# VectorE's order of work in the last stage of a graph network kernel: statistics before reciprocals

## The chip, the cores and the metric

One core of a Trainium2 chip. The metric is the device time of one execution in microseconds (us); the kernel before takes 2547.6 us, the median of 3 runs (2546.84 to 2548.98).

## What is computed

`x` has 50,000 rows of 128 float32 features, and there are 12,500 edges, each with a source row, a destination row (sorted) and 128 attributes. Cut to what matters:

```
x1 = layernorm(x + gnn0(x))                  # three layers, then a linear map of all of them
x2 = layernorm(x1 + x1 @ W.T + segment_sum((x1 @ W.T)[src], dst))
layernorm(v) = (v - mean(v)) / sqrt(var(v) + 1e-5)    # over the 128 features
```

The change lies in the last line, the last stage. The kernel computes it in two parts. The rows that no edge ends in need `layernorm(x1 + x1 @ W.T)`. The rows in which edges end need the sum over those edges as well. The weights are centred beforehand, so that the product has a mean of zero and only the variance is left to be found.

## The kernel before, in words

**Groups.** The 50,000 rows are 98 groups of 512 (128 partitions by R = 4 rows). A group is loaded by one 256 KB transfer and stored by another. For each group `g` of the last stage TensorE transposes it (`transpose_x2`, L1083), ScalarE copies the transposed tile out of PSUM (`copy_x2T`, L1232), TensorE multiplies it by the weights (`convolve`, L1097, 4 products of 128x128, written as 8 passes), VectorE takes the statistics of each of the four rows (`o_stats`, L854, four instructions) and aggregates them (`o_aggregate`, L861, four), ScalarE takes the square root (`root`, L1201, one 128x4 instruction), VectorE the reciprocal (`o_rstd`, L866, one 128x4 instruction) and ScalarE scales the four rows into the output buffer (`normalize_out`, L1246, four instructions). SyncE then stores it.

**Tiles.** The 12,500 edges are 98 tiles of 128. For each tile GpSimd gathers the source rows (L488), TensorE adds up those with the same destination (`sum_tile`, L986), VectorE carries a sum on to the next tile where a destination goes on there (`inject`, L695) and adds the destination's own row (`w_add`, L882). TensorE transposes that (`transpose_w`, L1103), ScalarE copies it (`copy_wT`, L1255), TensorE multiplies it by the weights (`convolve_tile`, L1108), VectorE adds the row (`e_add`, L886), ScalarE squares and adds up (`square_edges`, L1261), and every seven tiles there is one root (L1266) and one reciprocal (L891). VectorE scales the tile (`e_normalize`, L895), and GpSimd scatters it over the stored output (L557), when all output groups that its chunk of seven tiles touches have been stored.

**Order.** It is written out by hand, by `final_steps()`: step `g` of 100 names two tile steps, `a = 2 (g - 6)` and `b = a + 1`. In tile step `t` the parts stand at fixed lags. VectorE takes `e_add(t-5)`, `inject(t+1)`, `w_add(t)`, `e_normalize(t-15)`; TensorE takes `sum_tile(t)`, `convolve_tile(t-4)`, `transpose_w(t-2)`; ScalarE takes `copy_wT(t-2)`, `square_edges(t-6)`. A step on each engine, each in its own queue that is worked off in order:

- VectorE: `o_rstd(g-2)`, tile step a, (alone: `normalize_part(g-2)`), `o_stats(g-1)`, tile step b, `o_aggregate(g-1)`.
- ScalarE: `copy_x2T(g+1)`, tile step a, `normalize_out(g-2)`, tile step b, `root(g-1)`.
- TensorE: tile step a, `convolve(g)`, tile step b, `transpose_x2(g+2)`.
- SyncE: `load_x2(g+4)`, then `store_out(g-2)`.

The tiles fill steps 6 to about 57, the scaling of the last ones goes on to step 62. From group 63 on (`alone(g)` is true, L90 to L92) the tiles are over. VectorE then scales the last of a group's four rows itself (`normalize_part`, L873) and ScalarE waits for it before it scales the other three.

**Waits around the change.** `convolve(g)` writes the one of three PSUM banks that group g - 3 had, and waits until `normalize_out(g-3)` is done. There is one PSUM bank for the products of the tiles, so that `convolve_tile(t-4)` waits for `e_add(t-5)`, and one for their transposes. `o_stats` waits for `convolve`, `o_rstd` for `root`, `normalize_part` for `o_rstd`, `inject(t+1)` for `sum_tile(t)`. The squares, the copies and the root of ScalarE share one queue.

Of the kernel before, what the change touches and what calls it, by code (L numbers as in the profile page):

```python
# [88 lines left out]
def final_steps():  # L89

    for g in range(GROUPS + 2):
        yield g, 2 * (g - OPEN), 2 * (g - OPEN) + 1  # L92


def alone(g):

    return 2 * (g - OPEN) >= TILES + 2 * TILE_LAG


def gnn_kernel(nc, x, src, dst, edge_attr, eps, W1, b1, gamma, beta, W2, b2, lin_w, lin_b, Wc, out):  # L100
# [16 lines left out]
    with ExitStack() as ctx:  # L117
# [448 lines left out]
        def _(dve):  # L566
# [117 lines left out]
            def inject(l, t):  # L684

                c = CHUNK_OF[t]
                u = t - STARTS[c]
                dve.wait_ge(tile_sum, l * TILES + t)
                if l < LAYERS:
                    dve.wait_ge(msg_up, l * NSC + c + 1)  # L690
                    total, rows = psS[(t - 1) % 3], ea[(l * NSC + c) % RING]
                else:
                    dve.wait_ge(x2_src[c % RING_X2], 16 * x2_tiles(c))
                    total, rows = psW[(t - 1) % 2], got_x2[c % RING_X2]
                dve.scalar_tensor_tensor(rows[0:1, u, :], total[0:1, 0:D], cont[:, t:t + 1], rows[0:1, u, :],  # L695
                                         ALU.mult, ALU.add).then_inc(inj_up, 1)
# [153 lines left out]
            def o_stats(g):  # L850
                k = g % 2
                dve.wait_ge(o_mm, g + 1)
                for r in range(R):
                    last = dve.bn_stats(ystat[k][:, r, :], psO[g % 3][:, r * D:(r + 1) * D])  # L854
                last.then_inc(o_stat, 1)

            def o_aggregate(g):
                k = g % 2
                dve.wait_ge(o_stat, g + 1)
                for r in range(R):  # L860
                    last = dve.bn_aggr(ymv[k][:, r, :], ystat[k][:, r, :])  # L861
                last.then_inc(o_var, 1)

            def o_rstd(g):
                dve.wait_ge(o_std, g + 1)
                dve.reciprocal(ystd[g % 3][:, :], ystd[g % 3][:, :]).then_inc(o_rec, 1)  # L866

            def normalize_part(g):

                r = R - 1  # L870
                dve.wait_ge(o_rec, g + 1)
                dve.wait_ge(o_stored[g % OS], 16 * (g // OS))
                dve.tensor_scalar(o_out[g % OS][:, r, :], psO[g % 3][:, r * D:(r + 1) * D], ystd[g % 3][:, r:r + 1], None,  # L873
                                  ALU.mult).then_inc(o_part, 1)

            def w_add(t):

                c = t // CT
                dve.wait_ge(tile_sum, LAYERS * TILES + t + 1)
                dve.wait_ge(dst_in[c % 2], 16 * CT * (LAYERS * (CHUNKS // 2) + dst_rank(LAYERS, c) + 1))  # L880
                dve.wait_ge(w_T, t - TS + 1 if t >= TS else 0)
                dve.tensor_tensor(w_rows[t % TS][:, :], psW[t % 2][:, 0:D], hd[:, t, :], ALU.add).then_inc(w_up, 1)  # L882

            def e_add(t):
                dve.wait_ge(e_mm, t + 1)
                dve.tensor_tensor(hd[:, t, :], psE[:, 0:D], hd[:, t, :], ALU.add).then_inc(e_up, 1)  # L886

            def e_reciprocal(c):
                tiles = slice(c * CT, (c + 1) * CT)
                dve.wait_ge(e_std, c + 1)  # L890
                dve.reciprocal(e_rstd[:, tiles], e_rstd[:, tiles]).then_inc(e_rec, 1)  # L891

            def e_normalize(t):
                dve.wait_ge(e_rec, t // CT + 1)
                dve.tensor_scalar(hd[:, t, :], hd[:, t, :], e_rstd[:, t:t + 1], None, ALU.mult).then_inc(e_out, 1)  # L895

            def tile_step(t):
                if 0 <= t - 5 < TILES:
                    e_add(t - 5)
                if 0 <= t < TILES - 1:  # L900
                    inject(LAYERS, t + 1)
                if 0 <= t < TILES:
                    w_add(t)
                c, u = divmod(t - 8, CT)
                if 0 <= c < CHUNKS and u == CT - 1:
                    e_reciprocal(c)
                if 0 <= t - 15 < TILES:
                    e_normalize(t - 15)

            for g, a, b in final_steps():  # L910
                if g >= 2:
                    o_rstd(g - 2)
                tile_step(a)
                if g >= 2 and alone(g - 2):
                    normalize_part(g - 2)
                if 1 <= g <= GROUPS:
                    o_stats(g - 1)
                tile_step(b)
                if 1 <= g <= GROUPS:
                    o_aggregate(g - 1)  # L920

        @block.tensor
        def _(pe):
# [389 lines left out]
```

## Time and profile before

| | |
|---|---|
| median of 3 runs | 2547.6 us (2546.84 to 2548.98) |
| the profiled execution, its own time | 2546.07 us |
| its span | 2544.1 us |
| busy in the span: TensorE, VectorE, ScalarE, GpSimd | 91%, 47%, 50%, 48% |
| mean granted TensorE clock | 0.971 |
| last stage: first `o_stats` to the end of the span | 2230.0 to 2544.1 us |
| HBM traffic, mean over the span | 240 GB/s |

The profile is one execution on the core. The shares are means over stages with different limits; the last stage is the last eighth of the span. Time of an engine in which it did nothing is put down to what ended it. In a line of the timeline, "[0.36 <-ACT ystd L1201]" says that the engine sat idle for 0.36 us before that instruction and that ScalarE's instruction of line 1201 ended the wait. Instructions of a group overlap a little, so the distance from start to start is shorter than the duration. One transfer, wait or semaphore instruction costs no busy time.

### The profile page before, as it was taken

Reading aid. Unit: us, or ns where it says so; the run is one execution under the profiler, and the core shown is the slowest. Engines: PE = TensorE matmul, PEld = TensorE weight load, DVE = VectorE, ACT = ScalarE, POOL = GpSimd, SP = SyncE. Lnnn points to the kernel's source line nnn. Section 1 sums busy time; section 2 is a strip of 40 time slices with the busy share of each in tenths; the row PEclk is TensorE's granted clock in tenths of the full one; section 3 lists DMA queues with packets and bytes.
Section 4 is the critical chain, followed back from the end, with each engine's and each line's share of the span. In section 5 each row is a group of like instructions: output and inputs, shape, how many; then the busy total and the mean of one; then the engine's idle time right before and its main releaser. Section 6 shows DMA issues by size and latency. Waiting matters only on the chain.

```text
span 2544.1 us, 46165 instructions
## 1 busy us (share of the span) xinstructions
PE 2320.2 (91%) x13171; PEld 1682.2 (66%) x13171; DVE 1188.2 (47%) x4449; ACT 1271.8 (50%) x2880; POOL 1228.3 (48%) x1195
## 2 busy tenths in 40 slices
PE   6989979999997999999998898999999999977774
PEld 6989945555555985555554896666666666667763
DVE  5766633333333552333332553444444444468875
ACT  2333336666662336666664233444444444368884
POOL 6877567333225777615222777720142121177672
PEclk9999979999998999999999998999999999989998
DMA  7989948777777867878777884766666666566584
GB/s 238 312 304 330 320 145 287 269 263 271 263 258 240 264 201 239 285 250 280 270 251 246 265 266 158 237 216 198 209 222 208 211 203 210 187 198 196 177 271 162
DMA packets 363938, 609.35 MB, mean 240 GB/s; under 512 B 54443, under 2 KB 94606, under 8 KB 363690
## 3 DMA queue, kind: packets, MB, share of 16 engines
q1 hardware_dynamic: 326058, 534.29, 62.8%
q0 software_dynamic: 37632, 72.11, 9.7%
q8 instruction: 111, 1.82, 0.3%
q14 instruction: 137, 1.12, 0.1%
HBM read 328.73 MB, written 282.50 MB: 240 GB/s over the span
## 4 chain that ended last, share of the span: by engine, by line
PE 66%; DVE 7%; POOL 7%; issue 7%; DMA 5%; ACT 4%; SPq 2%; POOLq 0%; DVEq 0%; ACTq 0%
PE ps L1024 18%; PE ps L1018 17%; PE ps L1043 8%; PE ps L1010 5%; PE ps L941 5%; DMA z<-z_rows 4%; PE ps L1032 3%; POOL got L479 3%; POOL hd L509 2%; PE ps L986 2%; PE ps L966 2%; PE ps L1108 1%; PE ps L1097 1%; PE ps L991 1%; DVE ystat L854 1%
## 5 line engine op out<-in xcount | busy, mean ns | idle before, releaser
L509 POOL DMA_INDIRECT hd<-z_rows,dst_i x294 | 293.3, 998 | 954.8 <-DMA z_rows<-z_new 863.7
L1018 PE MATMUL ps<-zT,w 128*128 128x512 f32 x1176 | 561.9, 601 | 4.3 <-ACT zT L1162 4.3
L1024 PE MATMUL ps<-vT,w 128*128 128x512 f32 x1176 | 553.3, 593 | 0.0
L1173 ACT ACTIVATE vT<-ps,bn_bias,bn_scale 128x512 f32<-128x512 f32 x588 | 457.0, 777 | 55.6 <-PE ps L1018 16.8
L764 DVE COPY row<-ps 128x512 f32<-128x512 f32 x196 | 135.5, 691 | 606.6 <-PE ps L1032 603.7
L1018 PEld LDWEIGHTS ps<-zT,w 128*128 128x128 f32 x1176 | 225.4, 192 | 287.7 <-issue 280.9
L517 POOL DMA_INDIRECT z_rows<-hd,put_i x294 | 288.7, 982 | 116.5 <-issue 83.2
L941 PE MATMUL ps<-xg 128*128 128x128 f32 (+1 forms) x2352 | 321.0, 282 | 23.3 <-DMA xg<-h_rows 23.3
L941 PEld LDWEIGHTS ps<-xg 128*128 128x128 f32 (+1 forms) x2352 | 296.9, 198 | 24.4 <-DMA xg<-h_rows 24.4
L1024 PEld LDWEIGHTS ps<-vT,w 128*128 128x128 f32 x1176 | 200.7, 191 | 140.5 <-issue 140.5
L1010 PEld LDWEIGHTS ps<-ident,z 128*128 128x128 f32 x1176 | 146.4, 143 | 186.0 <-issue 123.9
L1191 ACT ACTIVATE hT<-ps,b_c 128x512 f32<-128x512 f32 x194 | 133.3, 687 | 261.6 <-PE ps L1024 261.6
L479 POOL DMA_INDIRECT got<-h_rows,src_i x196 | 225.3, 1150 | 59.7 <-issue 59.1
L1189 ACT ACTIVATE hT<-ps,b_c 128x512 f32<-128x512 f32 x98 | 67.3, 687 | 355.6 <-PE ps L1024 355.6
L695 DVE SCALAR_TENSOR_TENSOR ea<-ps,cont,ea 1x128 f32<-1x128 f32 x336 | 113.6, 338 | 213.7 <-PE ps L986 168.4
L1010 PE MATMUL ps<-ident,z 128*128 128x128 f32 x1176 | 181.1, 277 | 21.0 <-DMA z<-z_rows 20.1
L1156 ACT ACTIVATE tot<-ps,rep_c 128x128 f32<-128x128 f32 x294 | 107.3, 365 | 180.7 <-DVE ea L695 166.3
L771 DVE RECIPROCAL ystd<-ystd 128x4 f32<-128x4 f32 x98 | 17.4, 178 | 351.8 <-ACT ystd L1201 351.8
L1162 ACT COPY zT<-ps 128x512 f32<-128x512 f32 x294 | 169.4, 576 | 18.7 <-PE ps L1010 18.4
L986 PE MATMUL ps<-ea,eq 128*128 128x128 f32 x678 | 137.5, 285 | 29.7 <-DVE ea L695 28.1
L1043 PE MATMUL ps<-lin,got 128*128 128x128 f32 x784 | 151.8, 275 | 1.6 <-ACT hT L1189 1.6
L1043 PE MATMUL ps<-lin,hT 128*128 128x128 f32 x784 | 151.6, 275 | 0.0
(170 smaller groups left out, 3815.4 us busy)
## 6 DMA issues: line engine op xcount, KB each, us to landing
z<-z_rows SPq DMA_DIRECT2D x392, 256.0 KB
z_rows<-z_new SPq DMA_DIRECT2D x344, 256.0 KB, 4.1
h_cols<-hT SPq DMA_DIRECT2D x196, 256.0 KB
h_rows<-row SPq DMA_DIRECT2D x196, 256.0 KB, 2.8
xg<-h_rows SPq DMA_DIRECT2D x196, 256.0 KB
got<-h_cols SPq DMA_DIRECT2D x98, 256.0 KB, 2.7
ea<-h_cols SPq DMA_DIRECT2D x98, 256.0 KB, 3.1
xg<-y_rows SPq DMA_DIRECT2D x98, 256.0 KB, 4.0
```

The source lines that it names most:

```text
L479: pool.indirect_dma_start(got[k][:, u, :], None, rows, bass.IndirectOffsetOnAxis(src_i[:, t:t + 1], 0), bounds_check=rows.shape[0] - 1, oo ...
L509: pool.indirect_dma_start(hd[:, t, :], None, rows, bass.IndirectOffsetOnAxis(dst_i[:, t:t + 1], 0), bounds_check=rows.shape[0] - 1, oob_is ...
L517: pool.indirect_dma_start(Z_flat, bass.IndirectOffsetOnAxis(put_i[:, t:t + 1], 0), hd[:, t, :], None, bounds_check=NODES - 1, oob_is_err=F ...
L764: dve.tensor_copy(row[k][:, :, :], psR[:, :].rearrange("p (r d) -> p r d", d=D)).then_inc(row_up, 1)
L941: last = pe.matmul(psG[:, 0:D], rows, rows, start=first, stop=final)
L986: pe.matmul(total[:, 0:D], eq[:, t, :], rows[:, t - STARTS[c], :], start=True, stop=True).then_inc(tile_sum, 1)
L1010: last = pe.transpose(psZ[:, r * P:(r + 1) * P], z[q][:, r * D:(r + 1) * D], ident[:, :])
L1018: pe.matmul((psU0, psU1)[c][:, :], w1[:, c * D:(c + 1) * D], zT[n % 2][:, :], start=True, stop=True).then_inc(u_up, 1)
L1024: last = pe.matmul(psH[:, :], w2[:, c, :], vT[n % 2][:, c, :], start=c == 0, stop=c == 1)
L1043: last = pe.matmul(psL[g % 2][:, r * D:(r + 1) * D], cols[:, r * P:(r + 1) * P], lin[:, y, :], start=y == 1, stop=y == LAYERS)
L1162: act.copy(zT[n % 2][:, :], psZ[:, :]).then_inc(zT_up, 1)
L1173: act.activation(vT[n % 2][:, c, :], (psU0, psU1)[c][:, :], ACT.Relu, bias=bn_bias[:, c:c + 1], scale=bn_scale[:, c:c + 1]).then_inc(v_up, 1)
```

## The change

VectorE's order within a step of the last stage. The instructions themselves, their number, tiles, waits and the order on the other engines stay.

```diff
             for g, a, b in final_steps():
-                if g >= 2:
+                tile_step(a)
+                if 2 <= g and not alone(g - 2):
                     o_rstd(g - 2)
-                tile_step(a)
-                if g >= 2 and alone(g - 2):
-                    normalize_part(g - 2)
                 if 1 <= g <= GROUPS:
                     o_stats(g - 1)
                 tile_step(b)
                 if 1 <= g <= GROUPS:
                     o_aggregate(g - 1)
+                if 2 <= g and alone(g - 2):
+                    o_rstd(g - 2)
+                    normalize_part(g - 2)
```

So in the steps up to 64 the reciprocal moves from before tile step a to behind it. In steps 65 to 99 the statistics and their aggregation come first, then the reciprocal and VectorE's row of the group before.

## Rows read from the trace of the kernel before

**Rows 1.** Windows of the last stage, VectorE's reciprocals alone: us, busy (x count), clock, DMA share, GB/s.
```profile
2266.60:2432.00 165.40, 8.18 (x46) 1.00 0.59 189
2432.00:2448.00 16.00, 1.42 (x8) 1.00 0.88 283
2448.00:2520.00 72.00, 6.05 (x34) 1.00 0.82 267
```
**Rows 2.** Windows, all engines: PE, PEld, DVE, ACT, POOL busy (x), clock, DMA share, GB/s.
```profile
2266.60:2432.00 165.40, 130.09 (x1000) 117.93 (x1001) 136.02 (x781) 133.38 (x564) 118.38 (x119) 1.00 0.59 189
...
2460.00:2480.00 20.00, 15.00 (x111) 12.75 (x111) 15.87 (x95) 15.43 (x48) 14.69 (x17) 1.00 0.92 290
```
**Rows 3.** Waits, 2266.6 to 2432 us: in total, times, longest.
```profile
DVE ystd L866 <- ACT ystd L1201: 18.8, 46, 1.3
```
**Rows 4.** The chain that ended last, 2322 to 2330 us: start, us, what.
```profile
2325.07 0.46 PE ps L1108 x2
...
2327.94 0.22 ACT ystd L1201
...
2328.18 0.04 DVE ystd L866
...
2328.27 0.27 DVE hd L886
...
2328.68 0.46 PE ps L1108 x2
```
**Rows 5.** Timeline of one step with tiles: start, us, instruction, idle before it.
```profile
2325.56 0.87 DVE L854 BATCH_NORM_STATS2 ystat<-ps 128x6 f32<-128x128 f32 x4
...
2326.36 0.26 DVE L886 TENSOR_TENSOR hd<-ps,hd 128x128 f32<-128x128 f32 x1
2326.37 0.39 PE L986 MATMUL ps<-got,eq 128*128 128x128 f32 x2
...
2326.77 0.46 PE L1108 MATMUL ps<-wcT,mix 128*128 128x128 f32 x2
2326.80 0.34 DVE L695 SCALAR_TENSOR_TENSOR got<-ps,cont,got 1x128 f32<-1x128 f32 x1 [0.18 <-PE ps L986]
...
2327.06 0.27 DVE L882 TENSOR_TENSOR tot<-ps,hd 128x128 f32<-128x128 f32 x1
...
2327.26 0.27 DVE L895 TENSOR_SCALAR hd<-hd,e_rstd 128x128 f32<-128x128 f32 x1
...
2327.45 0.36 DVE L861 BATCH_NORM_AGGREGATE ymv<-ystat 128x2 f32<-128x6 f32 x4
...
2327.61 0.39 PE L986 MATMUL ps<-got,eq 128*128 128x128 f32 x2
```
**Rows 6.** Timeline of one step without tiles, VectorE scaling one row.
```profile
2488.73 0.18 DVE L866 RECIPROCAL ystd<-ystd 128x4 f32<-128x4 f32 x1 [0.36 <-ACT ystd L1201]
2488.95 0.35 DVE L873 TENSOR_SCALAR z_new<-ps,ystd 128x128 f32<-128x128 f32 x1
2489.22 0.88 DVE L854 BATCH_NORM_STATS2 ystat<-ps 128x6 f32<-128x128 f32 x4
...
2489.41 0.88 ACT L1246 ACTIVATE z_new<-ps,ystd 128x128 f32<-128x128 f32 x3 [0.24 <-DVE z_new L873]
2490.13 0.38 DVE L861 BATCH_NORM_AGGREGATE ymv<-ystat 128x2 f32<-128x6 f32 x4
...
2490.44 1.13 PE L1097 MATMUL ps<-wcT_self,vT 128*128 128x128 f32 x8 [0.49 <-ACT z_new L1246]
...
2490.87 0.18 DVE L866 RECIPROCAL ystd<-ystd 128x4 f32<-128x4 f32 x1 [0.36 <-ACT ystd L1201]
```
**Rows 7.** Timeline of GpSimd: the first scatter of each of the last two chunks.
```profile
2500.37 0.97 POOL L557 DMA_INDIRECT out_rows<-hd,put_i  x1 [15.70 <-issue]
...
2526.05 0.97 POOL L557 DMA_INDIRECT out_rows<-hd,put_i  x1 [17.06 <-issue]
```

## The prediction

> **What bounds the kernel now.** The change touches the last stage alone, so I went first to the windows of that stage. They show three stretches with three step lengths [rows 1]. From 2266.6 to 2432 us there are 46 steps with tiles, 165.40 / 46 = 3.596 us each. Then come 8 steps in 16 us with the last scalings. From 2448 us on there are 34 steps without tiles, 72 / 34 = 2.12 us each, 2.14 from one reciprocal to the next [rows 6]. In the first stretch no engine is full. Per step TensorE is busy for 130.09 / 46 = 2.83 us, VectorE for 2.96, ScalarE for 2.90 [rows 2], against 3.596. Something makes them wait for each other once a step.
>
> The waits say what it is. VectorE's reciprocal waits for ScalarE's root in every one of the 46 steps, 18.8 us in all, 0.41 each [rows 3]. Idle time costs only where it lies on the chain, so the chain is read next. It runs through exactly this place: root, reciprocal, `e_add`, `convolve_tile` [rows 4]. The two `convolve_tile` there start 3.61 us apart, which is the step. `e_add(a)` has nothing to do with the reciprocal; it only stands behind it in VectorE's queue. And the root stands in ScalarE's queue behind the squares of tile b, which wait for a transpose that waits for the same `e_add`. That is the ring: `e_add`, TensorE's tile and group work, ScalarE's copy, squares and root, reciprocal, `e_add`.
>
> **Steps with tiles.** The reciprocal goes behind tile step a, so `e_add(a)` starts as soon as `o_aggregate` has been issued and the ring is open. The root has the whole of tile step a, 0.18 + 0.26 + 0.20 + 0.19 = 0.83 us or more, to finish, against 0.41 that it was late: the reciprocal waits for nothing. Behind it wait `normalize_out(g-2)` and the bank for `convolve(g+1)`. ScalarE reaches `normalize_out` only after the copy and squares of tile a, some 1.4 us after `e_add(a)` has started (0.41 to `convolve_tile`, 0.6 to ScalarE's copy, 0.4 to its end); the reciprocal is done at 1.1. So its delay costs nothing. If that cover were gone, at most 0.3 us a step would come back, with two further steps of slack in the three banks.
>
> What is late next? I went through the rings that are left, with distances from start to start:
>
> - Ring 1, tile b: `sum_tile(b)` to `inject` 0.43, to `w_add` 0.26, to `e_normalize` 0.20, to `o_aggregate` 0.19 [rows 5]; aggregate to `e_add` about 0.30 (never seen without the wait; the four take 0.36 and overlap the next; ends 0.22 and 0.36); `e_add` to `convolve_tile` 0.41 [rows 4]; from there to `sum_tile(b)`, 2325.07 to 2326.37, 1.30 [rows 4, 5]. Sum 3.09.
> - Ring 2, tile a: `sum_tile(a)` to `inject` 0.43, then 0.26, 0.20, 0.19 to the reciprocal, 0.09 to the statistics (as reciprocal to `e_add` [rows 4]), 0.80 to `e_add(b)` [rows 5], 0.41 to `convolve_tile(b)`, 0.84 to the next `sum_tile(a)`, 2326.77 to 2327.61 [rows 5]. Sum 3.22.
> - The queues themselves: the busy times above, 2.83 to 2.96, overlaps not taken off.
>
> The longest decides: 3.22, with the small reciprocal of every seventh tile 3.24. The gain is 46 x (3.596 - 3.24) = 16.4 us. The bounds: 3.09 if ring 2 is shorter than I add it up (23.3 us gained); 3.45 if its hops are longer (below; 6.7 us).
>
> A rule speaks against part of this. The rows put four statistics 0.80 us before the next instruction, 0.20 each [rows 5]. The Trainium skill (VectorE: DVE Perf Modes, section The TRN2 errata) prices a VectorE instruction that reads PSUM at 120 cycles plus one per element, by which the four would take an estimated 1.03 us, ring 2 would be 3.45 and the gain of this stretch 6.7 us. The trace does not agree, with 0.80; the row decides.
>
> **The 8 steps of the last scalings.** There `e_normalize(a)` (0.19) moves in front of the reciprocal, where VectorE waits for the root. Five or six steps have it: 1.0 us less.
>
> **Steps without tiles.** Now the ring is VectorE and ScalarE alone: reciprocal, VectorE's row (0.22 later), statistics (0.27), aggregate (0.91), root and next reciprocal (0.74): 2.14 [rows 6]. After the change the root of group g - 1 stands behind `normalize_out(g-2)` in ScalarE's queue, and the statistics no longer wait for the reciprocal. The ring of one step is then reciprocal to row 0.22, to `normalize_out` 0.46, its three scalings about 0.76, root and reciprocal 0.33: 1.77. VectorE's own queue needs 0.91 + 0.30 + 0.22 + 0.27 = 1.70. But there is a longer one, through TensorE. The row of group G, `normalize_out(G)`, `convolve(G+3)` into the bank set free, its statistics, their aggregation, then the reciprocal and row of G + 2: 0.46 + 0.88 + 0.15 + 1.13 + 0.04 + 0.91 + 0.30 + 0.22 = 4.09 us [rows 5, 6] (the 0.04 is from `sum_tile`'s end to `inject`). It spans two steps, so a step is 2.045. In the order of before, this way had the slack of a whole aggregation and root; the new order spends it. So VectorE will wait for TensorE at the statistics, some 0.3 us a step. The gain is 33 x 0.095 = 3.1, less 0.8 for the first such reciprocal, which stands behind one more group's statistics and aggregate, plus 0.4 in the last step, where no statistics are waited for: 2.7 us. Bounds: a step of 1.97 (the transfers, below) and 2.25 (each hop 0.05 longer), 5 us gained or 4 lost.
>
> **What stays.** What is moved issues no transfer, and the loads and stores of a step are the same. GpSimd scatters the last two chunks after waits of 15.7 and 17.1 us for stored groups [rows 7], so that 20 us less leaves it in time; the last chunk and the 24 us behind the last reciprocals are unchanged. The first tiles of the stage wait for gathers and win nothing.
>
> **Sum.** 16.4 + 1.0 + 2.7 = 20.1 us off 2546.07, the profiled execution's own time: 2526.0. The median of the runs lies 1.5 above that execution, so 2527.5.
>
> **The rivals.** A difference under 0.2% (5 us) can't be told from none.
>
> 1. Ring 1 alone binds (3.09 a step): 23.3 + 3.7 = 27.0, 2520.5. For: the two differ by 0.13. Against: ring 2 has only one distance that the trace does not show directly. Chance 0.08.
> 2. Half the gain. A wait that I take as gone comes back in part, say ScalarE's copy waiting for each transpose, or the hops priced by instruction lengths, a step of about 3.42: 8 + 3 = 11, 2536.5. For: engines over 85% busy rarely interlock without gaps. Chance 0.13.
> 3. Nothing: the wait of 0.41 turns into one of the same size at `inject` for `sum_tile(a)`. For: `inject(b)` already waits 0.18 [rows 5]. Against: a fixed ring of 3.6 without the root would be needed, and I find none. 2546 to 2549. Chance 0.06.
> 4. Slower. Place: `transpose_x2` in the steps without tiles, waiting for its load. The DMA share is 0.92 at 2.14 us a step [rows 2], 1.97 us of all its engines' time a step, so at 2.045 it is 0.96, and the scatters now lie beside more of these steps. A load has two steps plus 0.6 us to land. If loads came so late that a step took 2.65 us, 34 x 0.51 would eat the 17.4 won before; at 2.9 the time is 2547.5 - 17.4 + 25.8 = 2556. Against: at a share of 0.92 nothing waits for a load, and a longer step takes load off the queue. Chance 0.04.
>
> **How the numbers follow.** The forecast has 0.69. Faster: it and rivals 1 and 2, 0.90. Same: 0.06. Slower: 0.04. The range goes from below rival 1, 2518 (ring 1 with the lower bound of the steps without tiles), to 2541, a gain of 6.5, where ring 2 is 3.45 and the last steps win nothing.
>
> **What would show it.** In the changed profile the wait of the reciprocal for the root in the steps with tiles should be gone; `inject` should wait for `sum_tile(a)` instead; 46 steps should take about 149 us. In the steps without tiles the reciprocals should stand 2.05 us apart, with a new wait of the statistics for `convolve`. The prediction is wrong if the tile step stays over 3.5 us, or if the steps without tiles are longer than 2.14.

## The result and the profile after

The changed kernel takes 2521.5 us, the median of 5 runs (2518.74 to 2531.8), against 2546.8 (5 runs, 2545.10 to 2548.98), 25 us between the medians. The ratio is 0.9907 (95% interval 0.9885 to 0.9928), a gain of 24 us. Run again beside the last experiment it was 2518.8, ratio 0.9905 (0.9885 to 0.9924). The forecast was 2527.5, a gain of 20.1. The profiled execution took 2521.46 us, with a span of 2519.6.

The windows of the changed kernel, first the reciprocals alone, then all engines (columns as in [rows 1, 2]; lines from 920 on are one higher than before):

```profile
2265.80:2411.00 145.20, 7.29 (x46) 1.00 0.68 210
2411.00:2428.00 17.00, 1.57 (x9) 1.00 0.90 297
2428.00:2494.00 66.00, 4.68 (x32) 1.00 0.88 289
...
2265.80:2411.00 145.20, 127.73 (x995) 117.68 (x994) 131.13 (x779) 126.84 (x560) 111.29 (x112) 1.00 0.68 210
```

The same 46 steps with tiles take 145 us instead of 165, with nearly the same work in them. VectorE is busy for 131 of 145 us, where it was 136 of 165 [rows 2]. The waits of that stretch:

```profile
PE ps L1109 <- DVE hd L886: 17.4, 45, 0.6
...
DVE ea L695 <- PE ps L987: 6.6, 22, 0.4
DVE got L695 <- PE ps L987: 5.7, 20, 0.3
...
DVE ystd L866 <- ACT ystd L1202: 0.4, 1, 0.4
```

The reciprocal's wait for the root was 18.8 us [rows 3]; it is 0.4. `inject` (L695) waits for `sum_tile` for 12.3 us in all. That is hardly more than the 10.3 us of before, but all of these waits stood in tile step b before and all stand in tile step a now, as they should when ring 2 is the longest. `convolve_tile` (now L1109) still waits for `e_add`, 17.4 us instead of 35. The chain through one step (start, us, what) no longer touches ScalarE:

```profile
2323.41 0.27 DVE hd L895
2323.67 0.09 DVE ystd L866
2323.76 0.78 DVE ystat L854 x4
2324.53 0.20 DVE hd L886
2324.74 0.14 issue
2324.87 0.46 PE ps L1109 x2
2325.33 0.11 PE ps L1104
2325.44 0.44 PE ps L1084 x4
2325.88 0.24 PE ps L987 x2
2326.11 0.02 issue
2326.14 0.06 DVE got L695
2326.20 0.20 issue
2326.41 0.12 DVE tot L882
2326.53 0.07 issue
2326.61 0.27 DVE hd L895
```

That is ring 2 of the prediction in its order: `e_normalize`, reciprocal, statistics, `e_add(b)`, `convolve_tile(b)`, `transpose_w`, `transpose_x2`, `sum_tile(a)`, `inject`, `w_add`, and `e_normalize` again, 2326.61 - 2323.41 = 3.20 us later. Before, the chain went root, reciprocal, `e_add`, `convolve_tile`, 3.61 us a turn [rows 4].

The steps without tiles, the chain again:

```profile
2470.39 0.36 DVE row L873
...
2471.88 1.14 PE ps L1098 x8
...
2473.05 0.90 DVE ystat L854 x4
...
2473.97 0.04 DVE ymv L861
...
2474.36 0.07 DVE ystd L866
...
2474.45 0.36 DVE z_new L873
```

From VectorE's row of one group through `convolve` to its row of the group after next it is 4.06 us, two steps. The single steps alternate, about 1.8 and 2.25 us: only every other one has VectorE waiting for `convolve`. The adjacent lines of [rows 6] closed after 2.14, within VectorE and ScalarE.

Where the time went, from reciprocal to reciprocal (the reciprocal of step 11 starts at 2266.66 before and 2265.88 after; steps 54, 57, 65 and 99 likewise):

| stretch | before | after | gain |
|---|---|---|---|
| first `o_stats` to step 11 | 36.7 | 37.2 | -0.5 |
| steps 11 to 54, full steps with tiles | 155.9 (3.625 each) | 138.0 (3.208 each) | 17.9 |
| steps 54 to 57, the last tiles | 9.5 | 7.9 | 1.6 |
| steps 57 to 65 | 16.1 | 15.6 | 0.5 |
| steps 65 to 99, without tiles | 72.7 (2.139) | 69.0 (2.031) | 3.7 |
| step 99 to the end of the span | 23.3 | 23.3 | 0.0 |

Together 23.2 us. The other 1.3 us lie ahead of the stage, which began at 2228.7 us instead of 2230.0 although nothing had been changed there.

The first line of the table hides a wait that is new. In the steps in which the first tiles wait for their gathers, the reciprocal now stands behind an `inject` that is held up for 4 us, and ScalarE's `normalize_out` (L1247) waits for it twice; before, it never waited there. From 2228 to 2266 us:

```profile
ACT row L1247 <- DVE ystd L866: 3.9, 1, 3.9
ACT z_new L1247 <- DVE ystd L866: 3.2, 1, 3.2
```

The stretch is only 0.5 us longer than before, and no run tells how much of that is due to these waits.

### The profile page after: what moved, and what is told of

It is laid out like the page before. It is cut to its first block, busy times and chain, and to the rows that moved or that the text cites. A ratio compares the mean times of both kernels' runs of the same rounds, so it can differ in the third digit from the quotient of the medians.

```text
span 2519.6 us, 46165 instructions
## 1 busy us (share of the span) xinstructions
PE 2317.7 (92%) x13171; PEld 1682.7 (67%) x13171; DVE 1182.5 (47%) x4449; ACT 1262.2 (50%) x2880; POOL 1227.4 (49%) x1195
## 4 chain that ended last, share of the span: by engine, by line
PE 68%; DVE 8%; POOL 7%; issue 7%; DMA 5%; ACT 3%; SPq 2%; POOLq 0%; DVEq 0%; ACTq 0%
PE ps L1025 19%; PE ps L1019 18%; PE ps L1044 9%; PE ps L1011 5%; PE ps L942 5%; PE ps L1033 3%; DMA z<-z_rows 3%; POOL got L479 3%; POOL hd L509 2%; PE ps L987 2%; DVE ystat L854 2%; PE ps L967 2%; PE ps L992 1%; DVE ea L682 1%; ACT ea L1147 1%
## 5 line engine op out<-in xcount | busy, mean ns | idle before, releaser
L1174 ACT ACTIVATE vT<-ps,bn_bias,bn_scale 128x512 f32<-128x512 f32 x588 | 457.0, 777 | 55.5 <-PE ps L1019 16.6
L695 DVE SCALAR_TENSOR_TENSOR ea<-ps,cont,ea 1x128 f32<-1x128 f32 x336 | 113.6, 338 | 210.9 <-PE ps L987 165.9
L771 DVE RECIPROCAL ystd<-ystd 128x4 f32<-128x4 f32 x98 | 17.4, 178 | 351.9 <-ACT ystd L1202 351.9
L987 PE MATMUL ps<-ea,eq 128*128 128x128 f32 x678 | 137.2, 284 | 32.1 <-DVE ea L695 29.7
L1044 PE MATMUL ps<-lin,ea 128*128 128x128 f32 x784 | 151.6, 275 | 0.0
```

Of the source, the lines that this page charges most:

```text
L987: pe.matmul(total[:, 0:D], eq[:, t, :], rows[:, t - STARTS[c], :], start=True, stop=True).then_inc(tile_sum, 1)
L1044: last = pe.matmul(psL[g % 2][:, r * D:(r + 1) * D], cols[:, r * P:(r + 1) * P], lin[:, y, :], start=y == 1, stop=y == LAYERS)
L1174: act.activation(vT[n % 2][:, c, :], (psU0, psU1)[c][:, :], ACT.Relu, bias=bn_bias[:, c:c + 1], scale=bn_scale[:, c:c + 1]).then_inc(v_up, 1)
```

## The experiments

All start from the changed kernel. "Full step" is the mean of steps 11 to 54, "group step" that of steps 65 to 99, from the reciprocals in the timeline of each profile.

| kernel | us, median | ratio to before | full step | group step |
|---|---|---|---|---|
| before | 2544.0 to 2546.8 | 1 | 3.625 | 2.139 |
| changed | 2521.5, 2518.8 | 0.9907, 0.9905 | 3.208, 3.217 | 2.031, 2.037 |
| tiles_only | 2525.7 | 0.9919 (0.9897 to 0.9940) | 3.213 | 2.149 |
| groups_only | 2541.4 | 0.9977 (0.9965 to 0.9989) | 3.623 | 2.026 |
| stats_last | 2555.3 (one run) | | 3.990 | 2.025 |
| reciprocal_last | 2549.6 (one run) | | 3.819 | 2.037 |
| transpose_early | 2517.2 | 0.9882 (0.9856 to 0.9907) | 3.061 | 2.052 |
| both_early | 2524.1 | 0.9927 (0.9899 to 0.9954) | 3.265 | 2.045 |
| fourth_bank | 2516.6 | 0.9897 (0.9871 to 0.9923) | 3.207 | 1.919 |
| all_three | 2520.9 | 0.9908 (0.9882 to 0.9934) | 3.269 | 1.901 |
| early_and_bank | 2510.4 | 0.9856 (0.9834 to 0.9877) | 3.063 | 1.952 |

**The two halves of the change, each alone.**

`tiles_only`, then `groups_only`:

```diff
                 tile_step(a)
-                if 2 <= g and not alone(g - 2):
+                if 2 <= g:
                     o_rstd(g - 2)
+                if 2 <= g and alone(g - 2):
+                    normalize_part(g - 2)
...
-                if 2 <= g and alone(g - 2):
-                    o_rstd(g - 2)
-                    normalize_part(g - 2)
```

```diff
+                if 2 <= g and not alone(g - 2):
+                    o_rstd(g - 2)
                 tile_step(a)
-                if 2 <= g and not alone(g - 2):
-                    o_rstd(g - 2)
```

> Only the first half of the change: the reciprocal behind tile step a in every step, VectorE's row and the statistics as before. Theory (the root and reciprocal were on the ring of the steps with tiles): steps with tiles 3.2 us instead of 3.6 as in the changed kernel, steps without tiles 2.14 as before, in all 20 to 21 us under the kernel before. Rival (the gain lies in the steps without tiles and what follows them): at most 4 us under it.

> Only the second half: statistics and aggregate first, then reciprocal and row, in the steps without tiles; the steps with tiles as before. Theory: a ring of two steps of 4.06 us through TensorE, 2.03 a step, less about 0.8 us once at the start: 2 to 3.5 us under the kernel before. Rival (the two halves need each other): no difference, steps of 2.14.

Measured: 21 us under the kernel before for the first half, with full steps of 3.21 and group steps of 2.15. The second half alone is 0.23% (6 us, interval 3 to 9) under it, with full steps of 3.62 and group steps of 2.03; the step lengths of its profile account for 3 of them, and where the rest comes from is not shown. Both rivals fall: the halves do not need each other, and the first is the change.

The steps 57 to 65 show the price of the second half, too. They take 14.8 us with the first half alone, 16.9 with the second alone, 16.1 before and 15.6 with both: 1.2 us won by covering the root with `e_normalize`, 0.8 lost once where the first lone group's reciprocal goes behind another group's statistics.

**Is it the rings?** `stats_last` leaves the reciprocal where the change put it and moves the statistics.

```diff
                 if 2 <= g and not alone(g - 2):
                     o_rstd(g - 2)
+                tile_step(b)
                 if 1 <= g <= GROUPS:
                     o_stats(g - 1)
-                tile_step(b)
```

> The changed kernel, but VectorE takes the statistics behind tile step b, right before their aggregate. The same instructions. Theory of the two rings: ring 2 (tile a) loses the 0.80 us of the statistics, ring 1 (tile b) gains them, 3.09 + 0.80 = 3.89 us a step, so some 43 x 0.69 = 30 us over the changed kernel, near 2551. Rival (VectorE's wait was the whole story, and the order of the rest is of no matter): 3.2 us a step, 2521.

The step is 3.99 us against 3.63 before, and the one run, 2555.3 us, is slower than all 13 of the kernel before beside it (at most 2553.1), although the reciprocal does not wait. Its chain is ring 1 with the statistics in it:

```profile
2322.41 0.81 DVE ystat L854 x4
...
2323.34 0.28 DVE ymv L861 x3
...
2323.94 0.46 PE ps L1109 x2
...
2325.40 0.24 PE ps L987 x2
...
2326.39 0.81 DVE ystat L854 x4
```

So the order of the rest matters more than the wait that was removed, and the rival falls. The excess over the 3.89 expected is 0.10, and it lies between the statistics and the aggregate. Other instructions start 0.80 us after the statistics do, the aggregate that reads them 0.90 us (0.91 in [rows 6], which the expectation did not use); from the aggregate to the next instruction it is 0.30 as elsewhere:

```profile
2322.34 0.87 DVE L854 BATCH_NORM_STATS2 ystat<-ps 128x6 f32<-128x128 f32 x4
2323.24 0.38 DVE L861 BATCH_NORM_AGGREGATE ymv<-ystat 128x2 f32<-128x6 f32 x4
2323.54 0.26 DVE L886 TENSOR_TENSOR hd<-ps,hd 128x128 f32<-128x128 f32 x1
```

`transpose_early` shortens ring 2.

```diff
+            def tile_step(t, between=lambda: None):      # TensorE
                 if 0 <= t < TILES:
                     sum_tile(LAYERS, t)
+                between()
...
-                tile_step(b)
-                if g + 2 < GROUPS:
-                    transpose_x2(g + 2)
+                tile_step(b, lambda: transpose_x2(g + 2) if g + 2 < GROUPS else None)
```

> The changed kernel, but TensorE takes the group's transposes between sum_tile(b) and convolve_tile(b), where it now waits 0.4 us for VectorE. Theory of the two rings: ring 2 loses the 0.44 us of the transposes, ring 1 decides with 3.09 us a step, 0.11 to 0.12 less: 5 us under the changed kernel, near 2516. Rival (the engines' own occupancy with its overlaps is the limit at 3.2): no difference, 2521.

Full steps of 3.06, where ring 1 had been added up to 3.09, and a chain that goes through `convolve` (L1098) and `sum_tile(b)` (L987), as ring 1 does:

```profile
2324.02 0.89 PE ps L1098 x8
2324.92 0.24 PE ps L987 x2
...
2327.09 0.89 PE ps L1098 x8
```

The rival of a limit by occupancy at 3.2 falls. The median is 4 us under the changed kernel's first, but the two intervals overlap; what is clear is the step length.

**What the prediction had costed at nothing.** `reciprocal_last` moves the reciprocal behind tile step b.

```diff
                 tile_step(a)
-                if 2 <= g and not alone(g - 2):
-                    o_rstd(g - 2)
                 if 1 <= g <= GROUPS:
                     o_stats(g - 1)
                 tile_step(b)
+                if 2 <= g and not alone(g - 2):
+                    o_rstd(g - 2)
```

> The changed kernel, but the reciprocal of the steps with tiles stands still later, behind tile step b. It tests what the prediction costed at nothing: that ScalarE's normalize_out does not wait for the moved reciprocal. Theory: now it would. Reciprocal to normalize_out 0.24, its scalings 1.02, copy_wT(b) 0.30, transpose_w and convolve 0.11 + 0.89, sum_tile(b) to inject 0.43, then 0.26 + 0.20 + 0.19 back to the reciprocal: a ring of 3.64 us a step, 43 x 0.43 = 18 us over the changed kernel, near 2540. Rival (only ring 1 and 2 count, the reciprocal is 0.09 us long wherever it stands): 3.18 a step, 2520.

It costs more than expected: 3.82 a step, 2549.6 us (one run). Its waits, 2270 to 2420 us:

```profile
ACT z_new L1247 <- DVE ystd L866: 20.8, 20, 1.1
ACT row L1247 <- DVE ystd L866: 20.2, 19, 1.1
...
PE ps L1104 <- ACT mix L1256: 16.7, 39, 0.5
```

`normalize_out` waits 1 us for the reciprocal in each step, and through the one bank of the tiles' transposes (L1104 waits for the copy L1256) TensorE waits behind it. The direction and the ring are as expected, its length was added up 0.18 short. In the changed kernel itself ScalarE's list has no such wait in the steps with tiles: the place behind tile step a is covered, that behind tile step b is not.

**A better order?** `both_early` also moves `convolve(g)` between `sum_tile(a)` and `convolve_tile(a)`:

```diff
-                tile_step(a)
-                if g < GROUPS:
-                    convolve(g)
+                tile_step(a, lambda: convolve(g) if g < GROUPS else None)
```

> The changed kernel with TensorE's group work in the two places where it waits: convolve(g) between sum_tile(a) and convolve_tile(a), transposes between sum_tile(b) and convolve_tile(b). Theory of the rings: ring 1 loses 0.89, ring 2 loses 0.44, and what is left is the occupancy of the engines, 2.85 to 2.95 us a step: 43 x 0.26 = 11 us under the changed kernel, near 2510. Rival (with all queues over 90% full the waits come back elsewhere): 3.06 as with the transposes alone, 2516.

The theory missed here, and so did the rival: 3.27 a step, longer than in the changed kernel. The chain of this kernel (L1259 are the squares, L1244 is `normalize_out`):

```profile
2323.72 1.13 PE ps L1098 x8
2324.85 0.22 PE ps L1109 x2
2325.08 0.12 PE ps L1104
...
2325.59 0.20 ACT e_sq L1259
2325.79 0.45 ACT z_new L1244 x2
...
2326.97 1.13 PE ps L1098 x8
```

`convolve(g)` waits for the bank that `normalize_out(g-3)` frees. Ahead of `convolve_tile(a)`, it makes the tile's transpose and copy wait as well, and the next `normalize_out` stands behind that copy in ScalarE's queue: `convolve`, `transpose_w`, copy, squares, `normalize_out`, the next `convolve`, 3.25 us. I had removed 0.89 us from ring 1 and closed a ring that I had not looked for. With the transposes moved alone the step was 3.06, so it is the move of `convolve` that did it.

**The group steps.** `fourth_bank` gives the groups from 63 on a fourth PSUM bank.

```diff
+        psO4 = psO + [B[3]]
+        def bank_of(g):
+            return psO4[(g - FIRST_ALONE) % 4] if alone(g) else psO[g % 3]
...
-                if g >= 3:
+                if g >= FIRST_ALONE + 3:
+                    pe.wait_ge(o_up, g - 3)
+                elif g >= 3:
                     pe.wait_ge(o_up, g - 2)
```

> The changed kernel with a fourth PSUM bank for the groups from 63 on (the bank of the tiles' products is free then). Theory (a step without tiles is half of a ring of 4.06 us that closes through convolve and the bank of group g-3): with the bank of g-4 the ring spans three steps, 1.35 us each, and the next limit is 1.77 us (reciprocal, row, scalings, root) or the transfers, 0.94 x 2.03 = 1.91 us a step beside the scatters: 1.8 to 1.9, 4 to 8 us under the changed kernel. Rival (VectorE and ScalarE alone set the 2.03, the wait for TensorE only fills a gap): no difference.

The group step falls from 2.03 to 1.92, 3.8 us over 34 of them (the medians differ by 5 us, with intervals that overlap), so the ring through the bank did set the 2.03. But 1.92 is a mean of two kinds of steps: 25 of the 34 take 1.74 to 1.79 us, the 1.77 that the prediction gave for the ring of one step, and 7 take 2.0 to 3.2. In each of the 7 the statistics wait for `convolve`, and just ahead of it in TensorE's queue the transposes had waited 0.7 to 1.9 us for a late load. Its waits, 2430 to 2490 us (L1092 is `transpose_x2`, L862 `o_stats`, L1108 `convolve`), and a window beside that of the changed kernel (second; columns as in [rows 2]):

```profile
PEld ps L1092 <- DMA z<-z_rows: 13.8, 17, 2.0
...
DVE ystat L862 <- PE ps L1108: 4.2, 6, 1.4
...
2440.00:2470.00 30.00, 23.44 (x188) 20.98 (x187) 26.76 (x159) 24.11 (x79) 22.92 (x24) 1.00 0.97 322
```

```profile
2440.00:2470.00 30.00, 22.99 (x176) 19.65 (x174) 24.53 (x146) 23.02 (x75) 22.99 (x24) 1.00 0.94 304
```

The chain that ended last spends 63% of 2440 to 2470 us in loads. One turn of it:

```profile
2441.66 0.34 SPq L396
...
2442.09 4.66 DMA z<-z_rows
...
2446.80 0.66 PE ps L1092 x4
```

The load stands in SyncE's queue right behind a store (L396), which itself waits for `normalize_out`, and lands 4.66 us later. Whether the busier transfer engines or this place in the queue makes it late was not tested: no run moves the load in that queue.

**Together.** `all_three` has both orders and the bank, `early_and_bank` the transposes and the bank alone. The changed kernel ran beside the latter once more.

> Both orders of TensorE and the fourth bank together. Theory: the stages add up, 11 + 4 to 8 us under the changed kernel, 2502 to 2507. Rival (the transfers and scatters, now squeezed into less time, take the place of the rings): no better than the better one of the two alone.

> The changed kernel with the group's transposes between sum_tile(b) and convolve_tile(b), and with the fourth bank in the steps without tiles; convolve stays where it was. Theory: steps with tiles 3.06 us (ring 1), steps without 1.92 (transfers), the two gains add up: 43 x 0.147 + 34 x 0.11 = 10 us under the changed kernel run beside it. Rival (the transfers of the earlier stage pile up): at most 6 us.

> The changed kernel itself once more, on the same chip beside the run above. Both theories: 20 to 27 us under the kernel before.

`all_three` keeps the long tile step of `both_early` (3.27) and the short group step (1.90), 2520.9 us; its expectation still counted the 11 us that `both_early` had been expected to give. `early_and_bank` is the fastest, 2510.4 us and a ratio of 0.9856 (0.9834 to 0.9877), against 0.9905 (0.9885 to 0.9924) for the changed kernel beside it. The intervals do not meet. The medians differ by 8.4 us, of the 10 expected; its runs spread from 2504 to 2522. The profile of it is the slowest of its executions: its last stage began 10 us later than that of the changed kernel beside it, so only its step lengths are used here.

## Why the prediction was right

**The ring that bound the kernel** was read correctly: one wait of 0.41 us in the waits, and a chain that passed through it. `tiles_only` shows that opening it gives 21 of the 24 us.

**The steps with tiles** were predicted at 3.22, or 3.24 with the small reciprocal, and measured at 3.208, on exactly the ring named; `transpose_early` (3.06 for 3.09) and `stats_last` (3.99 for 3.89) bear out the other. The mis-sized term is the gain of this stretch, 16.4 us for 19.5 measured. I subtracted a full step from a mean of 3.596 that had three short steps of the last tiles in it. The full steps before were 3.625, and the short ones became shorter as well. Like with like would have been 43 x (3.625 - 3.24) = 16.6 and another 1.6; the rest is the ring being 0.03 shorter than added up.

**From the sum to the median.** The median is 6.0 us under the forecast. Of these, 3.1 are the last stage (23.2 us gained for 20.1), 1.3 the earlier start of that stage, to which the change adds nothing, and 1.5 were added because the median had lain above the profiled execution, which it did not do again.

**What was costed at nothing.** That the moved reciprocal delays nobody held in the full steps, though the cover is thin: `normalize_out` starts 0.07 to 0.44 us after the reciprocal has ended, 0.16 on average, where the prediction had 0.3. It did not hold in the first tile steps (two waits, above). The sentence on what would come back without its cover, "at most 0.3 us a step", failed. `reciprocal_last` measured 0.61, since a wait of ScalarE is handed on through the single transpose bank to TensorE. I had counted the three banks of the groups as slack and not the one of the tiles.

**The 8 steps after the tiles and the steps without** came out at 0.5 + 3.7 = 4.2 us for 1.0 + 2.7 = 3.7. The two-step ring was 4.06 us for 4.09. The 8 steps gained more by the cover of the root (1.2 for 1.0), and the first lone reciprocal lost the 0.8 foreseen. The statistics wait for `convolve` in half of the steps only, 17 times 0.5 us, not in each 0.3: the ring spans two steps and the wait falls into every other.

**The rule on PSUM reads** (the Trainium skill, VectorE: DVE Perf Modes, section The TRN2 errata), by which four statistics would take an estimated 1.03 us, would have given a step of 3.45. The chain shows them at 0.78 to 0.81 where nothing is waited for, and the step at 3.21: the row decided rightly. A single one of them lasts 0.255 to 0.300 us in the changed kernel, near the 0.26 that the rule gives as an estimate for one; but they start 0.20 us apart, and adding up durations counts the overlap as time.

**The rivals.** Rival 1 (3.09) is what appears once ring 2 is shortened, not before. Rivals 2 and 3 did not come: `inject` waits 12.3 us in all for 10.3 before, so the reciprocal's 18.8 us did not come back there. Rival 4, late loads, is small in the changed kernel (TensorE's weights waited 1.5 us for three loads in the steps without tiles) and is what lengthens single steps in `fourth_bank`. GpSimd still waits before the last two chunks, as said, 6.0 and 14.4 us for 15.7 and 17.1 before:

```profile
2478.54 0.97 POOL L557 DMA_INDIRECT out_rows<-hd,put_i  x1 [5.99 <-DMA out_rows<-z_new]
...
2501.56 0.97 POOL L557 DMA_INDIRECT out_rows<-hd,put_i  x1 [14.39 <-issue]
```

## What to carry to other kernels

With hand-ordered queues, add up every closed way through them, from start to start, including the ways through reused buffers, and take the longest. Here that gave the two steps of the changed kernel, `transpose_early` and `stats_last` to 0.1 us or better; it was 0.18 short for `reciprocal_last` and missed `both_early` by more than 0.3, where a ring had been overlooked. A small instruction that waits is dear for what stands behind it in its queue, so put between it and its producer work that nobody needs it for, but not so much that its own consumer waits. Before an instruction is moved forward into a gap, look at what it itself waits for: whatever then stands behind it inherits that wait.

## What the runs showed of the hardware

- With the transfer engines' share at 0.97 and 322 GB/s (`fourth_bank`, 2440 to 2470 us), TensorE's weights waited for 256 KB loads 17 times in the 60 us around that window, 13.8 us in all; with 0.94 and 304 GB/s in the same window of the changed kernel three times in 66 us, 1.5 us in all. That the share is the cause is not shown.
- The reciprocal of 128x4 takes 0.178 us after a wait and 0.15 to 0.16 on average when VectorE comes to it from other work. Four statistics hold VectorE's queue for 0.80 us if the next instruction does not read them, for 0.90 if it is their aggregate.
- The untouched stages moved the start of the last one by up to 10 us between executions, more than several of the effects studied. Step lengths inside a profile were steady to 0.01 us where medians were not: 3.208 and 3.217, 2.031 and 2.037 for the changed kernel in two profiles. Where loads came late they were not: 1.919, 1.901 and 1.952 in the three kernels with the fourth bank.
